# A causal mask moved from TensorE to DVE in the self-attention of a two-layer decoder

## The diff under test

The mask tile becomes f32, and TensorE no longer puts it into PSUM: the scores start their banks themselves. DVE, once the scores of a round are there, adds the mask to the two diagonal blocks of each head in PSUM, in two instructions of 128x256, drains, and then takes the maxima. The wait for the finished mask moves from TensorE to DVE.

```diff
--- before.py
+++ after.py
@@ -137,7 +137,7 @@
         bo = sb("bo", [P, D])
         cos = sb("cos", [P, 2, SEQ])
         sin = sb("sin", [P, 2, SEQ])
-        mask_qk = sb("mask_qk", [P, P], BF16)
+        mask_qk = sb("mask_qk", [P, P])
         v = sb("v", [P, 2, TB, HD])
         raw = sb("raw", [P, DEEP, 2, SEQ])
         swapped = sb("swapped", [P, DEEP, 2, SEQ])
@@ -355,6 +355,7 @@
             def _(dve):
                 dve.wait_ge(first_in, 80)
                 dve.wait_ge(v_weights_in, 32)
+                dve.wait_ge(consts, 2)
 
                 def take_v(i):
                     b, t, half = i // 4, i // 2 % 2, i % 2
@@ -380,6 +381,11 @@
 
                 def maxima(g):
                     dve.wait_ge(s_done, g + 1)
+                    for h in range(2):
+                        diagonal = PS[:, score_bank(g, h), :].rearrange("p (a n) -> p a n", a=2)[:, :, 0:P]
+                        nc.vector.tensor_tensor(diagonal, diagonal, mask_qk[:, :].unsqueeze(1).to_broadcast([P, 2, P]),
+                                                ALU.add)
+                    dve.drain()
                     for h in range(2):
                         for t in range(TB):
                             nc.vector.tensor_reduce(neg_max[:, g % 2, t, h:h + 1],
@@ -447,7 +453,6 @@
             def _(pe):
                 mm = nc.tensor.matmul
                 pe.wait_ge(first_in, 80)
-                pe.wait_ge(consts, 2)
 
                 def bank_free(unit):
                     if before[unit] is None:
@@ -487,17 +492,13 @@
                 def scores(g):
                     if g:
                         pe.wait_ge(exp_ready, 4 * (g - 1) + 2)
-                    for h in range(2):
-                        diagonal = PS[:, score_bank(g, h), :].rearrange("p (a n) -> p a n", a=2)[:, :, 0:P]
-                        mm(diagonal, core.ident16[:], mask_qk[:, :].unsqueeze(1).to_broadcast([P, 2, P]),
-                           start=True, stop=False, skip_group_check=True)
                     pe.wait_ge(qk_ready, 2 * g + 2)
                     for t in range(TB):
                         for h in range(2):
                             rows = slice(DH * h, DH * h + DH)
                             last = mm(PS[:, score_bank(g, h), t * P:t * P + (t + 1) * P],
                                       q[rows, g % DEEP, t * P:(t + 1) * P], k[rows, g % DEEP, 0:(t + 1) * P],
-                                      start=False, stop=True, skip_group_check=True)
+                                      start=True, stop=True, skip_group_check=True)
                     last.then_inc(s_done, 1)
 
                 def turn_probs(g):
```

## The computation

```python
q = x @ Wq + bq
kv = x @ Wkv + bkv
k, v = jnp.split(kv, [H * DQK], axis=-1)
q = _rope(q.reshape(b, s, H, DQK).transpose(0, 2, 1, 3))
k = _rope(k.reshape(b, s, H, DQK).transpose(0, 2, 1, 3))
v = v.reshape(b, s, H, DV).transpose(0, 2, 1, 3)
scores = jnp.einsum('bhqd,bhkd->bhqk', q, k) * (1.0 / np.sqrt(DQK))
causal = jnp.tril(jnp.ones((s, s), dtype=bool))
scores = jnp.where(causal[None, None], scores, -jnp.inf)
probs = jax.nn.softmax(scores, axis=-1)
out = jnp.einsum('bhqk,bhkd->bhqd', probs, v)
out = out.transpose(0, 2, 1, 3).reshape(b, s, H * DV)
return out @ Wo + bo
```

## Baseline

| | |
|---|---|
| time, median of 3 | 1924.7 us (1923.01 to 1925.57) |
| time of the profiled execution | 1927.91 us |
| its span, first to last instruction | 1926.2 us |
| TensorE (PE) busy | 1549.1 us, 80% |
| weight loads (PEld) busy | 1126.3 us |
| VectorE (DVE) busy | 938.4 us, 49% |
| ScalarE (ACT) busy | 649.9 us, 34% |
| GpSimd (POOL) busy | 424.1 us, 22% |
| mean granted TensorE clock | 0.892 |

### One profiled run, no edit

How to read it: one execution, slowest core, us unless ns; L and a number is a source line. 1 busy time by engine, 2 the same in 40 slices (tenths; PEclk the granted TensorE clock), 3 DMA queues, 4 the chain that set the end, 5 groups by cost and what they waited for, 6 DMA issues and landing times. The chain is left out here.

```text
span 1926.2 us, 35983 instructions
## 1 busy us (share of the span) xinstructions
PE 1549.1 (80%) x13318; PEld 1126.3 (58%) x13338; DVE 938.4 (49%) x2399; ACT 649.9 (34%) x1704; POOL 424.1 (22%) x480
## 2 busy tenths in 40 slices
PE   5989999995997699959953648885488359999984
PEld 3667777763665588824423633544255339999973
DVE  2656667662453356557774224654365331222217
ACT  1444444441443355624410114430355003333320
POOL 2445555542000100022110000121100281111113
PEclk9999999997998699979985869887699559999997
DMA  6681111111000400033443330000100545555532
GB/s 226 210 267 45 44 40 45 42 37 41 1 2 1 148 1 1 1 76 91 131 85 58 80 100 12 1 1 0 48 1 1 196 148 181 177 189 180 180 132 90
DMA packets 134739, 159.41 MB, mean 83 GB/s; under 512 B 55968, under 2 KB 106568, under 8 KB 133288
## 3 DMA queue, kind: packets, MB, share of 16 engines
q1 hardware_dynamic: 128984, 147.21, 25.8%
q0 software_dynamic: 3408, 9.38, 1.4%
q10 hardware_dynamic: 2176, 0.52, 0.2%
HBM read 99.13 MB, written 41.16 MB: 73 GB/s over the span
## 5 line engine op out<-in xcount | busy, mean ns | idle before, releaser
L3089 ACT ACTIVATE eb_hidden<-PS,eb_tile_bias 128x128 f32<-128x128 f32 x312 | 88.9, 368 | 223.9 <-PE PS L3328 223.9
L3328 PEld LDWEIGHTS PS<-eb_xt,eb_up 128*128 128x128 f32 x1248 | 153.1, 194 | 4.9 <-DVE eb_xt L3192 0.9
L3328 PE MATMUL PS<-eb_xt,eb_up 128*128 128x128 f32 x1248 | 153.8, 277 | 0.5 <-DVE eb_xt L3192 0.5
L3339 PE MATMUL PS<-eb_down,eb_hidden 128*128 x624 | 147.4, 379 | 0.0
L474 PE MATMUL PS<-XT,sa_wqk 128*128 128x256 f32 x512 | 130.4, 399 | 14.6 <-DMA sa_wqk<-in_sa_wqk 14.6
L325 ACT ACTIVATE sa_probs<-PS,sa_neg_max 128x128 f32<-128x128 f32 (+1 forms) x256 | 103.9, 421 | 67.6 <-DVE sa_neg_max L385 67.0
L3216 DVE TENSOR_SCALAR eb_yrow<-PS,eb_row_weight 128x256 f32<-128x256 f32 x39 | 18.9, 484 | 207.7 <-PE PS L3339 207.7
L3339 PEld LDWEIGHTS PS<-eb_down,eb_hidden 128*128 128x128 f32 x624 | 112.6, 190 | 12.1
L269 POOL TENSOR_TENSOR sa_swapped<-sa_swapped,sa_sin 128x512 f32<-128x512 f32 x64 | 87.5, 1367 | 130.1 <-DMA sa_swapped<-sa_raw 130.1
L474 PEld LDWEIGHTS PS<-XT,sa_wqk 128*128 128x128 f32 x512 | 94.3, 194 | 37.1 <-DMA sa_wqk<-in_sa_wqk 12.7
L3054 POOL DMA_INDIRECT eb_pairs<-eb_yrow,eb_row_to_i x39 | 37.4, 959 | 242.4 <-DVE eb_yrow L3216 235.8
(11 more groups left out here) (440 smaller groups left out, 3351.6 us busy)
## 6 DMA issues: line engine op xcount, KB each, us to landing
eb_up<-in_eb_up SPq DMA_DIRECT2D x39, 1024.0 KB, 5.6
eb_rows_in<-empty_rows SPq DMA_DIRECT2D x18, 1040.0 KB, 7.6
sa_swapped<-sa_raw SPq DMA_DIRECT2D x256, 64.0 KB, 2.0
mp_shifted<-mixer_v_t SPq DMA_DIRECT2D x64, 128.0 KB, 3.3
eb_down<-in_eb_down SPq DMA_DIRECT2D x8, 1024.0 KB, 16.6
eb_xrow<-eb_rows_in SPq DMA_DIRECT2D x39, 130.0 KB, 4.5
eb_pair<-eb_pairs SPq DMA_DIRECT2D x8, 512.0 KB, 4.2
ea_up<-in_ea_up SPq DMA_DIRECT2D x8, 384.0 KB, 7.5
```

Source lines behind the costliest of these rows:

```text
L3089: nc.scalar.activation(hidden[:, h % 2, m, :], half_banks(h)[:, m, :], ACT.Relu, bias=tile_bias[:, h // 2, n:n + 1])
L3328: last = mm(half_banks(h)[:, m, :], up[:, j % UB, c, (h % 2) * (HB // 2) + m, :], xt[:, j % 2, c, :], start=c == 0, stop=c == KC - 1)
L3339: last = mm(PS[:, 4 + j % 2, a * D:(a + 1) * D], hidden[:, h % 2, m, a * P:(a + 1) * P], down[:, bass.ds(e, 1), (h % 2) * (HB // 2) + m, : ...
```

## Measured

Run time stayed within half a per cent, up by 0.32%.

The changed kernel takes 1929.9 us (median, 1924.72 to 1939.63) against 1924.8 us: a ratio of 1.0032, 95% interval [1.0019, 1.0045]. It is slower by about 5 us.

What follows compares the result with a forecast made beforehand. The prediction took TensorE to bound settled self-attention, with a DVE, ScalarE, swap DMA and GpSimd loop binding partly in early rounds. About -11 us plus 4 us gave -7 us: 1917.5 us, range 1908 to 1931.

Steps and rivals of the forecast that it cites:

- The gain of TensorE: Self-attention rounds: taking two mask products out of TensorE's stream saves 0.21 to 0.31 us a round.
- the low end: 0.21 us a round on TensorE: the issue gap ahead of the scores' weights may well remain after the transposes.
- 44 rounds, 9 to 14 us: TensorE's gain counted over the 44 or so self-attention rounds in which TensorE is the limit: 9 to 14 us.
- The adds, priced at 0.95 us a round: DVE's two 128x256 adds from PSUM, 0.42 us each, plus drain; mostly fit into 1.1 us waits for swapped halves.
- this loop: Adds delay maxima, exponents, raw q and k on ScalarE, whose swap DMA GpSimd awaits; spans two rounds, binds partly early.
- The early rounds: The 20 or so early self-attention rounds, where the loop binds in part: 0.2 us lost each, 4 us.
- The other side, 1934 us: Loop binds early rounds fully, eats TensorE's later gain: half of 0.95 us lost in 20 rounds; slower over 0.2%: chance 0.21.

## Looking back

### Why the prediction was wrong

The prediction was 1917.5 us, faster, with 1908 to 1931 as its range; the time was 1929.9 us, slower by a ratio of 1.0032 [1.0019, 1.0045].

**The main cause.** DVE's two adds lie in a chain that had too little room for them: DVE's work in its order, maxima, exponents, raw copies on ScalarE, swap DMA, GpSimd, and DVE again. They take 0.83 us of it in every round. In most rounds this is hidden, but TensorE pays it in one or two rounds of each eight, in full in the round in which x is turned, and there nearly the whole gain of the other rounds goes. Measured by halves over 45 settled rounds: taking the products out of TensorE won 7.6 us, the adds on top of that lost 6.6, and so the whole change won 1.0 (6.5, 6.3 and 0.3 over the five whole sequences among them). In the eight rounds in which large DMAs that clear rows for a later block hold up the swap DMAs, the change cost a further 3.9 us, and the products won nothing there. With the adds alone, on top of the kernel before, the program took 1941.6 us (1.0076 [1.0047, 1.0105]).

**How it looks in the trace.** DVE in the round in which x is turned (start, us, engine, line, idle before it). Before:

```profile
224.31 1.48 DVE L376 TENSOR_TENSOR sa_q<-sa_rot,sa_swapped 128x256 f32<-128x256 f32 x1 [1.16 <-POOL sa_swapped L269]
225.72 0.41 DVE L378 TENSOR_TENSOR sa_k<-sa_rot,sa_swapped 128x256 f32<-128x256 f32 x1
226.06 0.16 DVE L391 RECIPROCAL sa_rden<-sa_den 128x4 f32<-128x4 f32 x1
226.14 0.65 DVE L365 TENSOR_TENSOR sa_v<-PS,sa_bv 128x512 f32<-128x512 f32 x1
226.72 0.94 DVE L397 COPY sa_probs_t<-PS 128x768 f32<-128x768 f32 x1
227.59 0.80 DVE L416 TENSOR_SCALAR XW<-sa_y,sa_mean_var,sa_rstd 128x256 f32<-128x256 f32 x2
228.30 1.14 DVE L385 TENSOR_REDUCE sa_neg_max<-PS 128x1 f32<-128x128 f32 x4
```

and after, with what ScalarE and TensorE make of it:

```profile
230.24 0.94 DVE L403 COPY sa_probs_t<-PS 128x768 f32<-128x768 f32 x1
231.11 0.80 DVE L422 TENSOR_SCALAR XW<-sa_y,sa_mean_var,sa_rstd 128x256 f32<-128x256 f32 x2
231.82 0.75 DVE L386 TENSOR_TENSOR PS<-PS,sa_mask_qk 128x256 f32<-128x256 f32 x2
232.65 1.15 DVE L391 TENSOR_REDUCE sa_neg_max<-PS 128x1 f32<-128x128 f32 x4
...
233.37 0.37 ACT L325 ACTIVATE sa_probs<-PS,sa_neg_max 128x128 f32<-128x128 f32 x1 [2.40 <-DVE sa_neg_max L391]
...
234.97 0.85 ACT L316 ACTIVATE sa_raw<-PS,sa_bqk 128x256 f32<-128x256 f32 x2
...
235.87 0.66 PE L546 MATMUL PS<-ident,XW 128*128 128x128 f32 x4 [1.70 <-ACT sa_raw L316]
```

Between the arrival of the swapped halves and the maxima DVE has no idle time at all, before or after: every instruction begins as the one ahead of it ends. The adds push the maxima from 231.82 to 232.65. The exponents begin behind the maxima, the raw copies behind the exponents, and the turning of x takes the PSUM bank that the raw copies of the same step empty. TensorE stands still for 1.70 us there, where it had been 0.44. With the products taken out and no adds it stood still for 0.88 us on the mean of five turns, with the adds alone for 1.28: the adds account for 0.82 to 0.84 us, and the rest is TensorE coming earlier to a wait that does not end earlier.

**Point by point.**

- *The gain of TensorE was put at 0.21 to 0.31 us a round.* It measured 0.21 to 0.22 (6.18 to 5.96 us and the like). The issue gap ahead of the scores' weights stayed, as the low end assumed: it is 0.17 us after the change, 0.21 before.
- *It was counted over 44 rounds, 9 to 14 us.* This was too much even without the adds: 7.6 us in 45 rounds (6.5 in 40). The round with the turning of x waits for ScalarE, not for TensorE's own work, and didn't get shorter (7.50 us without the products, 7.28 with them).
- *The adds, priced at 0.95 us a round, were to fit mostly into DVE's waits for the swapped halves, 1.1 us a round.* This is the step that failed. The price was near (0.83 us), the place was not. The 1.1 us was a mean over rounds, and the wait stands behind the maxima in DVE's order, at the addition of q. The adds stand ahead of the maxima. What they delay, by way of the exponents, are the raw copies that feed the swaps, so the wait moves along with them: over 38 rounds it fell by 9.4 us only (42.8 to 33.4), against 28.2 us of adds, and GpSimd's wait for the swap DMA rose by 7.6 (55.1 to 62.7). DVE lost more of its idle time elsewhere (its wait for the output projection fell from 14.5 to 4.3 us). The prediction even named this loop, but charged it to the early rounds alone.
- *The early rounds were charged 4 us, 0.2 in each of 20.* Rounds 8 to 15 lost 3.9, so the sum was met, but in part by luck: it fell in eight rounds, at 0.5 us each, and some 1.5 us of it is TensorE's lower clock behind one wait, which no term stood for (1.11, 1.49 and 1.29 us for three groups of products that take 0.66, 0.82 and 0.93 at full clock). With the clearing DMAs taken out of these rounds the change cost 1.6 us there; spread over later rounds they cost 13.5 us with the adds (about 6 of it by the clock, as estimated from the windows in which its mean fell to 0.96) and 1.8 without. So it is shown that swaps held up by other DMAs cost more where the adds have used up the slack; how the rest of the early 3.9 us divides is not.
- *The other side, 1934 us, was that the loop would bind fully in the early rounds and eat TensorE's later gain too.* That is what happened, and about half as dear: 5 us in place of 9.

A first theory of the measured loss, that it comes only from the PSUM bank that the turning of x shares with the raw copies, fell as well: with x turned three steps later, the changed kernel took 1926.7 us and the kernel before 1918.9. The round that had held the turn was then free of the wait, but the scores of the two short rounds of each sequence waited 5.7 us for exponents in its place.

What stays open: the medians differ by 5.1 us, the two traces place 2.9 of it ahead of the last round's scores (0.65 of this before the first scores), and no run here tells where the rest lies.

### What to carry to other kernels

Idle time of an engine in the mean is no room for new work: what counts is whether the new instruction stands between the engine that sets the end and what that engine waits for, in its worst round. Work that goes from a full engine to one with a third of its time free can still lose, as here, if it lies in such a loop. Slack that hides late transfers has a value that the settled rounds don't show: in these runs the same clearing DMAs, spread over settled rounds, cost 1.8 us with the slack and 13.5 without it. And that spreading was worth more than the change: it alone took the kernel before to 1914.2 us (0.9949 [0.9930, 0.9968]).

### What the runs showed of the hardware

Some additions on DVE take a microsecond longer when they meet GpSimd. In the changed kernel (start, us, engine, line):

```profile
125.46 1.26 POOL L281 TENSOR_TENSOR XW<-XW,sa_bo 128x512 f32<-128x512 f32 x1
```

```profile
125.53 1.47 DVE L377 TENSOR_TENSOR sa_q<-sa_rot,sa_swapped 128x256 f32<-128x256 f32 x1 [2.67 <-POOL sa_swapped L269]
```

The addition of q takes 0.42 us in most other rounds; here it ends 0.28 us after GpSimd's. The Trainium skill, page "SBUF — State Buffer", section "SBUF: two separate sides", says that DVE and GpSimd share a pair of SBUF ports, and that where DVE reads two inputs from SBUF and GpSimd reads SBUF too, the one that starts first holds the pair for its whole instruction while the other waits. This trace agrees: GpSimd started 0.07 us earlier, and the addition took 1.47 us in place of 0.42. The collision was there before the change as well (1.48 us at 224.31), so it is part of the chain and not of the difference.

TensorE's granted clock fell after two of the longest waits. In the changed kernel, windows around the first turning of x:

```profile
130.00:134.00 4.00, 0.49 (x3) 0.45 (x3) 3.78 (x9) 2.45 (x10) 1.26 (x1) 0.91 1.03 346
134.00:136.00 2.00, 2.00 (x12) 1.67 (x10) 0.76 (x4) 0.60 (x1) 1.61 (x2) 0.50 1.07 342
136.00:138.00 2.00, 2.00 (x17) 1.37 (x17) 1.70 (x3) 0.00 (x0) 0.00 (x0) 0.83 0.53 147
```

The six transposes of the probabilities behind that turn, after and before the change:

```profile
134.46 1.49 PE L512 MATMUL PS<-ident,sa_probs 128*128 128x128 f32 x6
```

```profile
130.88 0.82 PE L511 MATMUL PS<-ident,sa_probs 128*128 128x128 f32 x6
```

TensorE had waited 3.51 us for ScalarE, and from 134 to 136 us the granted clock was 0.50, the level of 1.2 GHz: the six transposes took 1.49 us there and 0.82 in other rounds. At the same place before the change the wait was 2.67 us and the transposes took 0.82. With the clearings spread, the wait of 4.12 us was followed by the same:

```profile
334.00:336.00 2.00, 2.00 (x10) 1.85 (x10) 0.00 (x0) 0.60 (x1) 1.07 (x2) 0.50 0.29 71
```

These two waits were thus paid for once more behind them. The Trainium skill, page "TensorE: Matmul & The Clock Gate", section "Part 1: The HAM clock gate", says that the clock has two levels, 1.2 and 2.4 GHz, and that an idle TensorE falls to the lower one; these traces agree.
